# The squared norms of q in four column groups of the array

## The chip, the cores and the metric

The kernel runs on one core of a Trainium2 chip. The time is that of the device for one execution, in microseconds (us). Before the change three executions gave 1066.77, 1068.73 and 4425.39 us; the median, 1068.73 us, is the number that a change is held against.

## What is computed

For x of 8 sequences x 512 tokens x 256 channels the reference computes an attention block and then an expert block. The attention over tokens is the part that the change touches:

```python
def _token_diffusion(x, Wqk, Wv, Wo, tau):        # 16 heads of 16 channels
    qk = (x @ Wqk).reshape(b, n, H, dh).transpose(0, 2, 1, 3)
    v = (x @ Wv).reshape(b, n, H, dh).transpose(0, 2, 1, 3)
    dot = jnp.einsum('bhnd,bhmd->bhnm', qk, qk)
    q2 = jnp.sum(qk * qk, axis=-1)
    logits = (2.0 * dot - q2[..., :, None] - q2[..., None, :]) / math.sqrt(dh)
    attn = jax.nn.softmax(logits * tau, axis=-1)
    return (attn @ v, heads joined) @ Wo
```

A channel attention of the same form on 256 x 256 products follows, then layer norms, and then for each token the two best of 8 experts, each a 256 -> 1024 -> 256 network with a gelu.

## The kernel before

**Stages.** Stage 1 goes through the 8 sequences ("batches", b) one after the other; it does the attention of batch b, and beside it the preparation of batch b+1 ("pre": transposes of the normalized x, q, its norms, v), what follows the attention for batch b-1 ("post": output projection, channel attention) and the routing of batch b-2 ("late"). Stage 2 runs the experts over blocks of gathered rows, stage 3 adds and normalizes.

**Order.** A batch has 16 positions. The tables PRE_AT, POST_AT, LATE_AT, EARLY_AT and FIRST_AT say at which position each step stands; every engine walks the same table (`schedule`) and does its own share of each step. At each position TensorE first does the scores of two heads (line 1001, PS from OPA and OPB, two buffers), then the steps of the table, then a quarter of the products with v (line 984: four products, each into its own 32 partitions of PO). ScalarE does the two exponentials (line 608), then its share of the steps; a unit's scores wait until the exponential of the unit two before is done. At position 5 stands the projection of the last batch (`proj`, line 1064), at position 6 `sq` and `np` with `nf` before them, at position 7 the first transpose of the routing (`z3t0`, line 1140).

**The norms.** The score's two norm terms are rows of the operands OPA and OPB: for each head and token -q2/2 as three bf16 parts. `sq` makes them: SQ (128 channels x 512 tokens for each half m of the channels) is the moving operand of an f32 product with a 0/-0.5 matrix, so that 16 heads x 512 tokens arise in 16 partitions of the PSUM bank PA, summed over the two halves (line 1041). VectorE copies that to NF (`nf`, line 726), which sets the bank free for v, and splits it into the three parts NP (`np`, lines 732 to 738). SyncE stores NP to the DRAM tensor norm_parts by one transfer (`store_norms`, line 386), between the stores of the two halves of q (`store`, line 380). `load_keys` and `load_queries` read q_parts (lines 330 and 338) and then, after a wait for n_stored, norm_parts (lines 332 and 340) into OPA and OPB for each group g of 4 heads; TensorE waits for op_loaded[g] at positions 0, 4, 8 and 12. All these transfers but those of the first group's keys in the first batch, which ScalarE issues, stand in SyncE's one queue, in program order.

Of the kernel before, what the change touches and what calls it, by code (L numbers as in the profile page):

```python
# [11 lines left out]
B, N, D = 8, 512, 256  # L12
H, DH = 16, 16
# [3 lines left out]
P = 128  # L17
# [26 lines left out]
BANK = POST_USES // 2  # L44
LOADS = 16 * 11
PARTS = 16 * 3
SPARE = 8


CONST = {}  # L50
_at = 0
for _name, _width in [("ident", P), ("lower", P), ("ones", P), ("neg_half", P), ("indicator", 2 * H),
                      ("iota8", 4 * NE), ("region", 4 * NE), ("token", B * C), ("steps", NE * STEPS_E),
                      ("before", VE * VE), ("regions", VE), ("expert_steps", VE), ("unit", LEFT),
                      ("offset", LEFT), ("single", 3 * SINGLES), ("lane", 1), ("lanes", 2 * HALVES),
                      ("dump", BLOCKS)]:
    CONST[_name] = (_at, _width)
    _at += _width
# [73 lines left out]
def at_least(eng, sem, value):  # L132

    if not isinstance(value, int) or value > 0:
        eng.wait_ge(sem, value)
# [28 lines left out]
def program(nc, x, weights, vecs, consts, experts1, experts2, out):  # L164
# [11 lines left out]
    with outer:  # L176
# [16 lines left out]
        def const(name):  # L193
            a, w = CONST[name]
            return KT[:, a:a + w]
# [63 lines left out]
        QR = sb("QR", [P, KC, N], f32)  # L259
        QP = sb("QP", [P, KC, 3, N], bf16)  # L260
        SQ = sb("SQ", [P, KC, N], f32)
        NF = sb("NF", [H, 2, N], f32)
        NP = sb("NP", [H, 3, N], bf16)
        ZERO = sb("ZERO", [P, C * ROW], f32)
        OPA = sb("OPA", [KA, 2, 8 * N], bf16)
        OPB = sb("OPB", [KA, 2, 8 * N], bf16)
# [58 lines left out]
        def load_keys(eng, b, g):  # L325

            a, first = operand(OPA, g), g % 2 * 4
            v = qs[g // 2].rearrange("k d h n -> (k d) h n")[:, first:first + 4]
            for at, parts in ((0, 3), (3, 2), (5, 1)):
                eng.dma_start(a[DH * at:DH * (at + parts)], v[0:DH * parts]).then_inc(op_loaded[g], 16)  # L330
            eng.wait_ge(n_stored, 16 * (b + 1))
            eng.dma_start(a[6 * DH:6 * DH + 3], ns[:, 4 * g:4 * g + 4, :]).then_inc(op_loaded[g], 16)

        def load_queries(eng, b, g):

            o, first = operand(OPB, g), g % 2 * 4
            for at, part in ((5, 2), (4, 1), (3, 1), (2, 0), (1, 0), (0, 0)):
                eng.dma_start(o[DH * at:DH * at + DH], qs[g // 2][part][:, first:first + 4]).then_inc(op_loaded[g], 16)
            eng.wait_ge(n_stored, 16 * (b + 1))
            eng.dma_start(o[6 * DH + 3:6 * DH + 6], ns[:, 4 * g:4 * g + 4, :]).then_inc(op_loaded[g], 16)  # L340

        def others_emptied(pe, b):
# [16 lines left out]
        def sync_program(sp):  # L359
            xv = x.rearrange("(b p c) e -> b p c e", p=P, c=C)  # L360
            sp.dma_start(X[:, 0:C, :], xv[0]).then_inc(x_loaded, 16)
            sp.dma_start(VV[:, :], vecs).then_inc(v_loaded, 16)
            sp.dma_start(KT[:, :], consts).then_inc(v_loaded, 16)
            wview = weights.rearrange("p (w k n) -> p w k n", w=6, k=KC)
            sp.dma_start(WA[:, :, :, :], wview[:, 0:2]).then_inc(w_loaded, 16)
            sp.dma_start(WB[:, 1:4, :, :], wview[:, 3:6]).then_inc(w_rest, 16)
            for h in range(H // KC):
                q, g = h % 4, h // 4
                at = 32 * q + DH * g
                sp.dma_start(WB[at:at + DH, 0, :, :], wview[DH * h:DH * h + DH, 2]).then_inc(w_rest, 16)  # L370
            for b in range(1, B):
                sp.dma_start(X[:, C * b:C * b + C, :], xv[b]).then_inc(x_rest, 16)
            sp.wait_ge(setup_pool, 5)

            def store(b, m):
                wait_alone(sp, qp_ready, KC * b + m + 1, alone)
                for g in (2 * m, 2 * m + 1):
                    at_least(sp, op_loaded[g], LOADS * b)
                for k in range(3):
                    sp.dma_start(qs[m][k].rearrange("d h n -> h d n"), QP[:, m, k, :]).then_inc(q_stored[m], 16)  # L380

            def store_norms(b):
                wait_alone(sp, np_ready, b + 1, alone)
                for g in range(GROUPS):
                    at_least(sp, op_loaded[g], LOADS * b)
                sp.dma_start(ns.rearrange("x h n -> h x n"), NP[:, :, :]).then_inc(n_stored, 16)

            def load(b, m):

                wait_alone(sp, q_stored[m], PARTS * (b + 1), alone)  # L390
                at_least(sp, s_full, UNITS * b - UNITS // 2 * (1 - m))
                for g in (2 * m, 2 * m + 1):
                    if not (isinstance(b, int) and b == 0 and g == 0):
                        load_keys(sp, b, g)
                        load_queries(sp, b, g)

            def clear(b):

                sp.dma_start(rows.rearrange("(e b p r) f -> b p e (r f)", e=NE, b=B, p=P)[ds(b, 1)]
                             .rearrange("a p e f -> (a p) e f"),  # L400
                             ZERO[:, :].unsqueeze(1).to_broadcast([P, NE, C * ROW])).then_inc(rows_clear, 16)

            def att(b, par, pos, first):
                if pos == 0:
                    load(b, 1)
                if pos == 9:
                    clear(b)
                if isinstance(b, int) and b == B - 2 and pos == 4:
                    sp.dma_start(ys.rearrange("(p n r) e -> p n (r e)", p=P, r=C),
                                 ZERO[:, 0:C * D].unsqueeze(1).to_broadcast([P, TOK // P // C + DUMPS // C, C * D])).then_inc(choices_clear, 16)  # L410

            do = {"att": att}

            def sq(b, par):
                store(b, 0)
                store_norms(b)
                if isinstance(b, int) and b == 0:
                    sp.wait_ge(q_stored[0], PARTS)
                    load_queries(sp, b, 0)
                store(b, 1)  # L420
                load(b, 0)
            do["sq"] = sq
            return do
# [216 lines left out]
        def vector_program(dve):  # L640
# [82 lines left out]
            def norms(b, par):  # L723

                take(b, 4)
                v.tensor_copy(NF[:, 0, :], PA[0:H, :]).then_inc(pre_free, 1)
            do["nf"] = norms

            def parts(b, par):
                dve.wait_ge(pre_free, PRE_USES * b + 5)  # L730
                at_least(dve, n_stored, 16 * b)
                pre.did(v.tensor_copy(NP[:, 0, :], NF[:, 0, :]))
                pre.wait()
                pre.did(v.tensor_tensor(NF[:, 1, :], NF[:, 0, :], NP[:, 0, :], ALU.subtract))
                pre.wait()
                pre.did(v.tensor_copy(NP[:, 1, :], NF[:, 1, :]))
                pre.wait()
                v.tensor_tensor(NP[:, 2, :], NF[:, 1, :], NP[:, 1, :], ALU.subtract).then_inc(np_ready, 1)
# [203 lines left out]
        def tensor_program(pe):  # L942
# [94 lines left out]
            def sq(b, par):  # L1037
                ps = give(b, 4)
                for m in range(KC):
                    pe.wait_ge(sq_ready, KC * b + m + 1)  # L1040
                    i = t.matmul(ps[0:H, :], const("indicator")[:, H * m:H * m + H], SQ[:, m, :], start=(m == 0), stop=(m == KC - 1))  # L1041
                i.then_inc(pre_full, 1)
            do["sq"] = sq

# [349 lines left out]
def stage2(nc, made, tables, tables_ready, const, rows, ys, experts1, experts2, begun, PB, X, out):  # L1394
# [78 lines left out]
    def sync(sp):  # L1473
        sp.wait_ge(begun["begun_ready"], 1)
        sp.wait_ge(begun["pre_full"], PRE_USES * B)
        for m in range(KC):
            sp.wait_ge(begun["q_stored"][m], PARTS * B)
        sp.wait_ge(begun["n_stored"], 16 * B)
        for t in range(NUNITS):
            if t == BEGUN:  # L1480
                sp.wait_ge(tables_ready, 1)
# [17 lines left out]
    def gpsimd(pool, do):  # L1499
# [3 lines left out]
        def gather_rows(t):  # L1503
            if t == 0:
                pool.wait_ge(begun["begun_ready"], 1)
                pool.wait_ge(begun["pre_full"], PRE_USES * B)
                for m in range(KC):
                    pool.wait_ge(begun["q_stored"][m], PARTS * B)
                pool.wait_ge(begun["n_stored"], 16 * B)
            if t == 1:  # L1510
                pool.wait_ge(begun["rows_clear"], 16 * B)
            if t == BEGUN:
# [62 lines left out]
    def scalar(act, do):  # L1575
# [38 lines left out]
        def unit0(*_):  # L1614
            for m in range(KC):
                act.wait_ge(begun["q_stored"][m], PARTS * B)
            act.wait_ge(begun["n_stored"], 16 * B)
            bias(0)
            for n in range(PIECES):
                first_hi(0, n)  # L1620
            turned(0, 0)
# [302 lines left out]
def constants():  # L1924
# [3 lines left out]
    def put(name, value):  # L1928
        at, w = CONST[name]
        a[:, at:at + w] = np.broadcast_to(value, (P, w))  # L1930
# [3 lines left out]
    put("lower", p < q)  # L1934
    put("ones", 1)
    put("neg_half", np.where(p // CDH == q // CDH, -0.5, 0))
    put("indicator", np.concatenate([np.where(8 * m + p // DH == np.arange(H), -0.5, 0) for m in range(KC)], 1))
    put("iota8", np.tile(np.arange(NE), C))
    put("region", np.tile(np.arange(NE) * TOK, C))
    put("token", (np.arange(B)[None, :, None] * N + p[:, :, None] * C + np.arange(C)).reshape(P, -1))  # L1940
# [53 lines left out]
```

## Time and profile before

| | |
|---|---|
| median of three executions | 1068.73 us |
| lowest, highest | 1066.77, 4425.39 us |
| the profiled execution, first to last instruction | 5397.6 us |
| TensorE busy in it | 5349.5 us, 99% |
| ScalarE, VectorE, GpSimd busy | 766.1, 673.9, 381.4 us |
| f32 products of `sq` (line 1041) | 32 records, 83.5 us |

For the profiled execution the page gives the span, 5397.6 us, and no other time. It is five times as long as the median: in it each product of TensorE took several times what the median execution can have given it, with a granted clock of 1.00 throughout, while instructions of the other engines and transfers look as in any run. So it shows what the work is and in which order it waits, but TensorE's durations are not those of the median execution. An f32 product appears as two records; a busy share of 99% here means that nearly all other work was hidden behind TensorE.

### The profile page before, as it was taken

How to read it: one execution, taken by the hardware profiler on the slowest of the kernel's cores; microseconds unless marked ns; L12 is line 12 of the kernel's file. 1: busy time of each engine (PE TensorE's matmuls, PEld its weight loads, DVE VectorE, ACT ScalarE, POOL GpSimd, SP SyncE). 2: the span in 40 equal slices, each digit the busy share in tenths (PEclk: the TensorE clock that was granted, in tenths of full speed). 3: DMA queues.
4: the chain of work that ended last, by engine and by line, in shares of the span. 5: the costliest groups of instructions: out<-in, count | busy, mean ns of one | idle time of the engine just before them, and what ended most of it. 6: DMA issues, size and time to landing. Idle time of an engine off the chain costs nothing.

```text
span 5397.6 us, 16809 instructions
## 1 busy us (share of the span) xinstructions
PE 5349.5 (99%) x5468; PEld 3157.8 (59%) x5468; DVE 673.9 (12%) x1882; ACT 766.1 (14%) x1125; POOL 381.4 (7%) x347
## 2 busy tenths in 40 slices
PE   9999999999999999999999999999999999999997
PEld 3133334344253442434488788877777777778886
DVE  1001100111101111011111111111111111111112
ACT  1211111111111111111111111111111111111112
POOL 1000000000000000001001111000000000001001
DMA  2101010010100111010000011111100000011112
GB/s 83 47 15 47 13 50 20 3 47 20 50 17 6 47 59 37 21 44 24 25 21 24 17 29 33 28 28 28 28 25 25 25 25 25 23 25 41 41 39 66
DMA packets 57694, 171.10 MB, mean 32 GB/s; under 512 B 10384, under 2 KB 26896, under 8 KB 51728
## 3 DMA queue, kind: packets, MB, share of 16 engines
q1 hardware_dynamic: 38698, 137.99, 7.7%
q0 software_dynamic: 18768, 31.76, 3.1%
q8 instruction: 38, 0.62, 0.0%
q10 hardware_dynamic: 150, 0.41, 0.0%
q14 instruction: 40, 0.33, 0.0%
HBM read 98.55 MB, written 71.57 MB: 32 GB/s over the span
## 4 chain that ended last, share of the span: by engine, by line
PE 99%; POOL 0%; DMA 0%; ACT 0%; DVE 0%; issue 0%; SPq 0%; ACTq 0%; POOLq 0%
PE PH L1765 23%; PE PO L984 13%; PE PS L1001 13%; PE PB L1064 9%; PE PY L1796 7%; PE PY L1801 6%; PE PB L1796 4%; PE PY L1797 4%; PE PA L1051 3%; PE PA L1032 3%; PE PB L1797 2%; PE PT L1776 2%; PE PB L1098 2%; PE PB L1125 2%; PE PA L1041 1%; PE PA L1150 1%
## 5 line engine op out<-in xcount | busy, mean ns | idle before, releaser
L1765 PE MATMUL PH<-XP,W1P 128*128 128x512 f32 (+1 forms) x1104 | 1254.6, 1497 | 0.0
L1765 PEld LDWEIGHTS PH<-XP,W1P 128*128 128x128 f32 x1104 | 919.8, 920 | 310.5 <-issue 310.5
L984 PE MATMUL PO<-E,VA 128*32 128x512 f32 x1024 | 723.2, 2778 | 0.0
L1001 PE MATMUL PS<-OPB,OPA 102*128 102x512 bf16 x512 | 686.0, 1628 | 0.0
L1001 PEld LDWEIGHTS PS<-OPB,OPA 102*128 102x128 bf16 x512 | 101.8, 221 | 879.8 <-issue 879.8
L1796 PE MATMUL PY<-W2P,HP 128*128 128x512 f32 x288 | 501.7, 1742 | 0.0
L608 ACT ACTIVATE E<-PS,VV 128x1024 f32<-128x1024 f32 x256 | 285.5, 1115 | 1116.4 <-PE PS L1001 1116.4
L1064 PE MATMUL PB<-WB,OTN 128*128 128x256 f32 x256 | 344.2, 1707 | 0.0
L1801 PE MATMUL PY<-W2P,HP 128*128 128x256 f32 x480 | 331.9, 1049 | 0.0
L1796 PEld LDWEIGHTS PY<-W2P,HP 128*128 128x128 f32 x288 | 263.2, 914 | 106.8 <-issue 106.8
L1801 PEld LDWEIGHTS PY<-W2P,HP 128*128 128x128 f32 x480 | 323.0, 939 | 3.5 <-issue 3.5
L1064 PEld LDWEIGHTS PB<-WB,OTN 128*128 128x128 f32 x256 | 238.4, 932 | 107.5 <-issue 107.5
L1796 PE MATMUL PB<-W2P,HP 128*128 128x512 f32 x176 | 298.4, 1696 | 0.0
L1797 PE MATMUL PY<-W2P,HP 128*128 128x256 f32 x288 | 297.5, 1033 | 0.0
L1797 PEld LDWEIGHTS PY<-W2P,HP 128*128 128x128 f32 x288 | 264.1, 917 | 0.0
L1607 ACT ACTIVATE PH<-PH,B 128x512 f32<-128x512 f32 (+1 forms) x184 | 107.7, 597 | 1071.9 <-PE PH L1765 1071.8
L1706 DVE TENSOR_TENSOR HP<-PH,HP 128x512 fp32r<-128x512 f32 x156 | 107.9, 692 | 1103.7 <-ACT HP L1612 1103.7
L1598 ACT CAST W2P<-WG 128x512 fp32r<-128x512 f32 x92 | 56.7, 620 | 1124.5 <-PE PB L1797 647.6
L1796 PEld LDWEIGHTS PB<-W2P,HP 128*128 128x128 f32 x176 | 160.2, 910 | 71.1 <-issue 71.1
L1700 DVE TENSOR_TENSOR W2P<-WG,W2P 128x512 fp32r<-128x512 f32 x92 | 63.4, 692 | 1045.8 <-ACT W2P L1598 1045.8
L1533 POOL DMA_INDIRECT choice_rows<-Y,DI x78 | 122.1, 1566 | 993.9 <-DVE Y L1666 974.8
L984 PEld LDWEIGHTS PO<-E,VA 128*32 128x32 f32 x1024 | 29.9, 137 | 264.1 <-issue 263.7
(245 smaller groups left out, 3557.7 us busy)
## 6 DMA issues: line engine op xcount, KB each, us to landing
expert_rows<-ZERO SPq DMA_DIRECT2D x8, 4160.0 KB, 12.0
WG<-experts SPq DMA_DIRECT2D x23, 1152.0 KB, 5.1
WG<-experts SPq DMA_DIRECT2D x23, 1028.0 KB
OPB<-q_parts SPq DMA_DIRECT2D x192, 64.0 KB
q_parts<-QP SPq DMA_DIRECT2D x48, 128.0 KB
OPA<-q_parts SPq DMA_DIRECT2D x31, 192.0 KB
choice_rows<-ZERO SPq DMA_DIRECT2D x1, 5120.0 KB, 14.2
X<-x SPq DMA_DIRECT2D x8, 512.0 KB, 7.5
```

The costliest lines, as they stand in the source:

```text
L608: a.activation(E[:, s % 2, h, :, :], PS[:, u % 2, :, :], ACT.Exp, scale=vec("tau_t")[:, 4 * (s // 2) + h:4 * (s // 2) + h + 1]).then_inc(e ...
L984: i = t.matmul(PO[32 * h:32 * h + 32, :], VA[:, par, 2 * jp + jc, 4 * g + h, :], E[:, s % 2, h, jc, :], start=(jp == 0 and jc == 0), stop= ...
L1001: ins = t.matmul(PS[:, u % 2, jc, :], OPA[0:KA, m, key:key + P], OPB[0:KA, m, hh * N:hh * N + N], start=True, stop=True)
L1032: i = t.matmul(ps[:, :], mat(wqk, k, slice(m * P, m * P + P)), XT[:, k, :], start=(k == 0), stop=(k == KC - 1))
L1051: ins = t.matmul(ps[:, c * D:c * D + D], XT[:, k, cc * P:cc * P + P], mat(wv, k), start=(k == 0), stop=(k == KC - 1))
L1064: ins = t.matmul(ps[:, c * D:c * D + D], lhs[:, k, cc * P:cc * P + P], rhs(k), start=(k == 0), stop=(k == KC - 1))
L1098: i = t.matmul(ps[:, k * P:k * P + P], QC[:, c, k * P:k * P + P], QC[:, c, k * P:k * P + P], start=(c == 0), stop=(c == C - 1))
L1533: g.indirect_dma_start(out=ys, out_offset=IND(ap=DI[:, t % 3, i:i + 1], axis=0), in_=Y[:, t % 2, i, :], in_offset=None, compute_op=ALU.add ...
L1765: last = m.matmul(PH[:, u % BANKS, at:at + w], W1P[:, a, k * HID + c * P:k * HID + c * P + P], XP[:, o, k, 0:w], start=(k == 0 and (a, o) ...
L1796: m.matmul(sums(i), HP[:, 0, at:at + P], W2P[:, c, :, :], start=(c == 0), stop=(c == HC - 1), skip_group_check=True)
L1797: last = m.matmul(sums(i)[:, 0, :], HP[:, 1, at:at + P], W2P[:, c, 0, :], start=False, stop=(c == HC - 1), skip_group_check=True)
L1801: last = m.matmul(PY[:, i, :], HP[:, a, at:at + P], W2P[:, c, o, :], start=(c == 0 and (a, o) == terms[0] and i % 2 == 0), stop=(c == HC - ...
```

## The change

`sq` now makes four f32 products in place of two. Each takes one half m of the channels (8 heads) and one half of the tokens (256), has a stationary operand of 32 columns (8 heads and 24 columns of zeros) and writes to its own 32 partitions of PA, at 32 (2m + half); nothing is summed over m any more, since each head lies in one half. NF and NP become 128 partitions x 256 tokens, of which the first 8 of each 32 hold norms, and are written by the same five VectorE instructions over all 128 partitions. SyncE stores NP by four transfers of 8 partitions x 3 parts x 256 tokens, so n_stored counts 64 for a batch. The loads are as they were. A tensor APART, which nothing uses, keeps the place that NF and NP had for each partition in SBUF. On no engine does an instruction change its place among the others; on TensorE two products become four at the same place, and in SyncE's queue one transfer four.

```diff
+NORM_STORES = 16 * 4
...
-        NF = sb("NF", [H, 2, N], f32)
-        NP = sb("NP", [H, 3, N], bf16)
+        NF = sb("NF", [P, 2, N // 2], f32)
+        NP = sb("NP", [P, 3, N // 2], bf16)
+        sb("APART", [P, 7 * N // 4], f32)
...
-            eng.wait_ge(n_stored, 16 * (b + 1))
+            eng.wait_ge(n_stored, NORM_STORES * (b + 1))
...
-                sp.dma_start(ns.rearrange("x h n -> h x n"), NP[:, :, :]).then_inc(n_stored, 16)
+                for m in range(KC):
+                    for half in range(2):
+                        at = 32 * (2 * m + half)
+                        sp.dma_start(ns[:, H // KC * m:H // KC * (m + 1), N // 2 * half:N // 2 * (half + 1)].rearrange("x h n -> h x n"),
+                                     NP[at:at + H // KC, :, :]).then_inc(n_stored, 16)
...
-                v.tensor_copy(NF[:, 0, :], PA[0:H, :]).then_inc(pre_free, 1)
+                v.tensor_copy(NF[:, 0, :], PA[:, 0:N // 2]).then_inc(pre_free, 1)
...
                 for m in range(KC):
                     pe.wait_ge(sq_ready, KC * b + m + 1)
-                    i = t.matmul(ps[0:H, :], const("indicator")[:, H * m:H * m + H], SQ[:, m, :], start=(m == 0), stop=(m == KC - 1))
+                    for half in range(2):
+                        at = 32 * (2 * m + half)
+                        i = t.matmul(ps[at:at + 32, 0:N // 2], const("indicator"), SQ[:, m, N // 2 * half:N // 2 * (half + 1)],
+                                     start=True, stop=True)
                 i.then_inc(pre_full, 1)
...
-    put("indicator", np.concatenate([np.where(8 * m + p // DH == np.arange(H), -0.5, 0) for m in range(KC)], 1))
+    put("indicator", np.where(p // DH == np.arange(32), -0.5, 0))
```

## Rows read from the trace of the kernel before

**Rows 1.** The page: the span, and busy time of each engine.
```profile
span 5397.6 us, 16809 instructions
PE 5349.5 (99%) x5468; PEld 3157.8 (59%) x5468; DVE 673.9 (12%) x1882; ACT 766.1 (14%) x1125; POOL 381.4 (7%) x347
```
**Rows 2.** Busy time by stretch, one batch of stage 1; clock, DMA share, GB/s last.
```profile
core 0: us, PE busy (x) PEld busy (x) DVE busy (x) ACT busy (x) POOL busy (x), PEclk, DMA share, GB/s
1055.40:1399.80 344.40, 344.40 (x350) 138.37 (x349) 38.79 (x136) 50.70 (x61) 15.28 (x17) 1.00 0.09 28
```
**Rows 3.** Groups of instructions by form: count, busy us, mean ns, idle before.
```profile
L984 PE MATMUL PO<-E,VA 128*32 128x512 f32 x1024 | 723.2, 2778 | 0.0
L1041 PE MATMUL PA<-SQ,KT 128*16 128x512 f32 x32 | 83.5, 2867 | 1.7 <-ACT QP L544 1.7
```
**Rows 4.** The chain of waits, positions 5 to 7: start, us, what.
```profile
1074.04 2.56 PE PB L1064 x2
1076.59 5.29 PE PO L984 x4
1081.88 5.29 PE PS L1001 x4
1087.17 7.40 PE PA L1041 x3
1094.57 2.56 PE PO L984
1097.13 0.42 PE PA L1041
1097.55 5.29 PE PO L984 x2
1102.84 5.29 PE PS L1001 x4
```
**Rows 5.** ScalarE in order of time, positions 5 to 7: start, us, idle before.
```profile
1081.94 0.59 ACT L616 COPY OT<-PO 128x512 f32<-128x512 f32 x1 [25.36 <-PE PO L984]
1087.21 1.11 ACT L608 ACTIVATE E<-PS,VV 128x1024 f32<-128x1024 f32 x1 [1.44 <-PE PS L1001]
1105.62 1.12 ACT L608 ACTIVATE E<-PS,VV 128x1024 f32<-128x1024 f32 x1 [17.29 <-PE PS L1001]
```
**Rows 6.** ScalarE's copies of x at position 4, by form.
```profile
L553 ACT ACTIVATE X<-X,SM 128x256 f32 x16 | 8.3, 592 | 0.0
```
**Rows 7.** Instructions of NF and NP: ns min/median/max, first and last start.
```profile
L726 DVE COPY NF<-PA x8: 677/678/679, 58.5 to 2130.7; 16x512 f32<-16x512 f32 x8
L732 DVE CAST NP<-NF x8: 406/406/415, 59.2 to 2132.6; 16x512 bf16<-16x512 f32 x8
L734 DVE TENSOR_TENSOR NF<-NF,NP x8: 678/680/680, 59.7 to 2133.1; 16x512 f32<-16x512 f32 x8
```
**Rows 8.** VectorE groups by form, nearest to the new shapes.
```profile
L717 DVE CAST QP<-QR 128x512 bf16<-128x512 f32 x16 | 6.8, 427 | 0.5
L796 DVE COPY GS<-PB 128x256 f32<-128x256 f32 x8 | 3.4, 425 | 191.3 <-PE PB L1098 191.3
```
**Rows 9.** SyncE's issues in order of time: start, us; one batch.
```profile
1102.01 0.35 SPq L386 DMA_DIRECT2D norm_parts<-NP  x1
1103.71 1.84 SPq L380 DMA_DIRECT2D q_parts<-QP  x3
1117.82 0.30 SPq L340 DMA_DIRECT2D OPB<-norm_parts  x1
```
**Rows 10.** TensorE in order of time: the next batch's first scores.
```profile
1294.11 5.36 PE L1001 MATMUL PS<-OPB,OPA 102*128 102x512 bf16 x4
```
**Rows 11.** Instructions of norm_parts: issues, and time to landing.
```profile
DMA to landing us min/median/max: 1.7/1.7/1.8
```
**Rows 12.** SyncE's issues in order of time, before the first scores.
```profile
61.61 0.35 SPq L386 DMA_DIRECT2D norm_parts<-NP  x1
62.01 2.73 SPq L338 DMA_DIRECT2D OPB<-q_parts  x6
```
**Rows 13.** VectorE in order of time, position 5.
```profile
1079.51 1.38 DVE L862 TENSOR_SCALAR PAY<-X,MV,SM 128x256 f32 x4
```

More of the change, by code:

```diff
@@ L51 @@
 _at = 0
-for _name, _width in [("ident", P), ("lower", P), ("ones", P), ("neg_half", P), ("indicator", 2 * H),
+for _name, _width in [("ident", P), ("lower", P), ("ones", P), ("neg_half", P), ("indicator", 32),
                       ("iota8", 4 * NE), ("region", 4 * NE), ("token", B * C), ("steps", NE * STEPS_E),
@@ L338, in load_queries @@
                 eng.dma_start(o[DH * at:DH * at + DH], qs[g // 2][part][:, first:first + 4]).then_inc(op_loaded[g], 16)
-            eng.wait_ge(n_stored, 16 * (b + 1))
+            eng.wait_ge(n_stored, NORM_STORES * (b + 1))
             eng.dma_start(o[6 * DH + 3:6 * DH + 6], ns[:, 4 * g:4 * g + 4, :]).then_inc(op_loaded[g], 16)
@@ L730, in parts @@
                 dve.wait_ge(pre_free, PRE_USES * b + 5)
-                at_least(dve, n_stored, 16 * b)
+                at_least(dve, n_stored, NORM_STORES * b)
                 pre.did(v.tensor_copy(NP[:, 0, :], NF[:, 0, :]))
@@ L1477, in sync @@
             sp.wait_ge(begun["q_stored"][m], PARTS * B)
-        sp.wait_ge(begun["n_stored"], 16 * B)
+        sp.wait_ge(begun["n_stored"], NORM_STORES * B)
         for t in range(NUNITS):
@@ L1508, in gather_rows @@
                     pool.wait_ge(begun["q_stored"][m], PARTS * B)
-                pool.wait_ge(begun["n_stored"], 16 * B)
+                pool.wait_ge(begun["n_stored"], NORM_STORES * B)
             if t == 1:
@@ L1616, in unit0 @@
                 act.wait_ge(begun["q_stored"][m], PARTS * B)
-            act.wait_ge(begun["n_stored"], 16 * B)
+            act.wait_ge(begun["n_stored"], NORM_STORES * B)
             bias(0)
```

## The prediction, as it was made before the change ran

> **What bounds the kernel now.** I read the page first. TensorE is busy 5349.5 of 5397.6 us, so 48.1 us of the profiled execution have no TensorE work in them; ScalarE has 766.1 and VectorE 673.9 us [rows 1]. The median execution takes 1068.73 us, a fifth of that. So two clocks are in play: TensorE's work costs s microseconds in the median execution for each profiled one, and everything else costs what the trace says. A ceiling for s: if the 48.1 us stay and TensorE never waits more than it does here, s = (1068.7 - 48.1) / 5349.5 = 0.191. It must be lower, since with TensorE that fast other engines set the pace in places. Position 4 shows it: ScalarE has two exponentials of 1.11 us [rows 5] and four copies of x, 16 records in 8.3 us, so 2.1 us for four [rows 6], 4.3 us in all, against TensorE's two groups of 5.29 profiled us [rows 4], 2.0 us at s = 0.191. That is 2.3 us in one position of 16, and my estimate is three times as much for a batch, some 7 us or 56 us over eight, which alone brings s to 0.180; waits at the joints of the stages, hidden in the trace by slow products, come on top. I take s = 0.17, where the waits of the median execution are 1068.7 - 909.4 = 159 us. Below 0.15 they would be 266 us, a quarter of the run, for which I find no place. The bounds are 0.15 and 0.191.
>
> In one batch of stage 1 TensorE works 344.4 profiled us, 58.5 us at s = 0.17, ScalarE 50.7 and VectorE 38.8 us; the granted clock is 1.00, its upper level, 2.4 GHz [rows 2]. TensorE leads, but not by much, so the question is whether its work at position 6 is on the path. The Trainium skill ("TensorE: Matmul & The Clock Gate", "Back-to-back issue gap") gives a product of N columns N/2.4 ns, plus 2.5 ns; for the 512 columns of a score product, of which four take 5.29 us in the chain, that is 0.216 us and s would be 0.163, within my bounds; by it the same working gives a saving of some 8 us in place of 9. No run here yet shows TensorE at that pace.
>
> **TensorE's part.** The chain of waits at positions 5 to 7 reads: products with v 5.29, scores 5.29, `sq` and the products with v together from 1087.17 to 1102.84, scores 5.29 [rows 4]. Of these 15.67 us the products with v take 5.29, as everywhere, so `sq` costs 10.38: four records of 2.6 us in column group 0, one after the other. The one v-record pulled ahead in between, at 1094.57, belongs to other column groups and gains nothing, since group 0 still has its two records to do.
>
> After the change each product is two records of half the columns, 1.30 profiled us each. Whether four run side by side is shown by line 984: its records last 2778 ns each [rows 3], and eight of them, four heads in four column groups, take 5.29 us, the time of two. So four products of half the length take two records' time, 2.6 us, and the saving is 10.38 - 2.6 = 7.8 us a batch, 62 us over eight in the profiled state. In the median execution that is 7.8 x 0.17 = 1.33 us a batch (1.17 to 1.49 by the bounds of s). The Trainium skill ("TensorE: Matmul & The Clock Gate", Part 3) speaks against so full a gain: measured speedups fall short of the tile count, 3.07 times for four row tiles and 2.38 for three column tiles. By it the four would cost 10.38 / 3.07 = 3.4 profiled us and the saving would be 0.14 us less a batch; the v-products here show the full factor, so I keep that.
>
> **What of it is on the path.** I lay out positions 5 to 7 at s = 0.17, from the end of `proj`. TensorE: products with v to 0.90, scores of position 6 to 1.80, `sq` to 3.56, products with v to 4.46, first scores of position 7 to 4.91 (28.9 profiled us, 1076.59 to 1105.5). ScalarE: OT must wait for the v-products, 0.90, and takes 0.59 [rows 5], then the two exponentials of position 6, 2.23 us: free at 3.72. So it idles 1.19 us until 4.91 before its next exponential (in the trace the same gap reads 17.29 us [rows 5]). With `sq` shorter by 1.33 us the scores are there at 3.58, before ScalarE is free. From there to position 8 ScalarE has work without a gap (copies of the routing and of x2 beside the exponentials) and sets the pace, so the batch gains the gap, 1.19 us, and TensorE waits for the remaining 0.14. At s = 0.191 the gap is 1.69 and the whole 1.49 arrives; at 0.15 only 4.34 - 3.61 = 0.73 does. This happens for 7 batches, whose `sq` stands beside an attention: 7 x 1.19 = 8.3 us (5.1 to 10.4).
>
> What is late next: `z3t0` at position 7 needs the four instructions that end at 1080.89 [rows 13], 4.3 us after the end of `proj`, and TensorE comes there at 4.1 instead of 5.4. That is 0.2 us of wait for TensorE, and ScalarE wants the result only after its two exponentials, so I cost it at nothing; without that cover it would be 0.2 x 6 = 1.2 us.
>
> **VectorE's part.** The five instructions of NF and NP take 0.68, 0.41, 0.68, 0.41, 0.68, in sum 2.86 us, for 512 elements in 16 partitions [rows 7]. The nearest rows for 256 elements in 128 partitions are a copy out of PSUM of 425 ns, and for the casts 427 ns at 512 elements [rows 8], which half the length brings to something between 0.2 and 0.43; I take 0.25. In sum 3 x 0.425 + 2 x 0.25 = 1.78, so 1.1 us less a batch (0.7 to 1.2). VectorE is busy 38.8 us of a batch of about 60, and what stands behind these five, the split of q for the next batch, is wanted half a batch later. I cost it at nothing in the 7 batches.
>
> **SyncE's part.** Three transfers more, each an issue of 0.35 us like the present one [rows 9] (up to 0.61, as the stores of q, three in 1.84 us, cost): +1.05 us a batch in its queue, ahead of the second store of q and the loads for the next batch. In the trace the last of these loads is issued at 1118.1 and first used at 1294.1 [rows 9, 10]: 176 profiled us, 30 us at s = 0.17, of which 1.05 is nothing. The loads run after the same scores in either kernel, so their start hardly moves. The transfers land in 1.7 us [rows 11] and run side by side. Cost nothing in the 7 batches; if that cover were gone, 8 x 1.05 = 8.4 us.
>
> **The first batch** has no such cover: `sq`, NF, NP, the store, the loads of the first group and the first scores follow each other. TensorE gives 1.33, VectorE 1.1, SyncE takes 1.05 back; the wait for the norms' landing is hidden, before and after, behind the six loads of 2.73 us that are issued meanwhile [rows 12]. The net is 1.4 us, if no other chain (v, or the keys that ScalarE issues) ends last; bounds 0 and 1.9; I take half, 0.7.
>
> **Sum.** 8.3 + 0.7 = 9.0 us: 1068.7 - 9.0 = 1059.7. Against the profiled execution itself the sum would be 62 us, to about 5335, were it taken again in that state.
>
> **The rivals.** (a) ScalarE sets the pace of stage 1 throughout, and TensorE only waits less: for it, 50.7 against 58.5 us a batch [rows 2], near enough that a chain alternating between both may run on ScalarE at position 6 as well; against it, the long projection at position 5, after which ScalarE has run dry. Nothing is gained but the first batch: 1066.5 to 1069. (b) The four products don't run side by side, since all four read the same tile SQ and each needs its own weights; then TensorE's work is as before, columns for columns, and only VectorE's 1.1 us remain in the first batch: 1067 to 1069. Rows 3 and 4 speak against it. (c) The gain is larger: NF is ready sooner and VectorE has 1.1 us less before the post-attention chain goes on to position 8; if that chain, not ScalarE, paces positions 7 and 8, up to 2.4 us a batch: 1068.7 - 7 x 2.4 = 1051.9. (d) Slower: SyncE's queue. If in the median execution the loads of OPA and OPB end last before the first scores of a half, the 1.05 us stand in the path of each batch and hide all that TensorE saves: 1068.7 + 8.4 = 1077.1. It decides once the 30 us of slack fall below the 10 us of issues and 2 of landing; the trace says three times too far. (e) Something that the rows don't name, by over 2% to either side.
>
> **How the numbers follow.** The forecast, 1055 to 1063.5, gets 0.58; a half gain up to rival (a), 0.22 with it; (b) 0.05; (c) 0.07; (d) 0.04; (e) 0.04. The likeliest time is 1059.5, and the range that leaves out (d), (e) and the lower part of (c) is 1053 to 1070. A measurement of this kernel tells about 2% from no change, 21 us. All named cases lie within that: same 0.95, faster 0.03 and slower 0.02, from (e) and the extremes of (c).
>
> **What would show it.** In a profile of the changed kernel: eight records of line 1049 in place of four, starting nearly together in fours; between the scores of positions 6 and 7 a stretch of 7.9 profiled us in place of 15.7; NF and NP at 0.42 and 0.25 us; four issues of 0.35 us; ScalarE's idle before the first exponential of position 7 shorter by 7.8 profiled us. If the changed kernel's profile is of a quick execution, ScalarE idles nowhere between the end of OT at position 5 and x2 at position 8, and TensorE's wait before scores is for exponentials. The prediction is wrong if the four records follow each other, if SyncE's loads end last before scores, or if TensorE has waits at position 6 already.

## The result

Six executions of the changed kernel took 1056.18 to 1060.57 us, median 1059.35; six of the kernel before 1063.11 to 4425.39, median 1067.38. The ratio, in which the 4425.39 us execution has no part, is 0.9926 with a 95% interval of 0.9906 to 0.9947: 7.9 us faster (5.7 to 10.0), a difference of under 2%. The prediction said 1059.5 us, a gain of 9.0.

This time the profiled execution is one that answers to the median: 1059.99 us, of which the span is 1058.2. The page begins:

```profile
span 1058.2 us, 16897 instructions
PE 964.4 (91%) x5500; PEld 658.0 (62%) x5500; DVE 667.6 (63%) x1882; ACT 732.0 (69%) x1125; POOL 402.9 (38%) x347
```

Against [rows 1] only TensorE's busy time is of another size, 964.4 us for 5349.5, and ScalarE and VectorE, 14 and 12% busy there, are now 69 and 63%. The groups of the norm products and of the products with v (count, busy us, mean ns, idle before), which answer to [rows 3]:

```profile
L1049 PE MATMUL PA<-SQ,KT 128*32 128x256 f32 x64 | 5.1, 391 | 1.7 <-ACT QP L550 1.7
L990 PE MATMUL PO<-E,VA 128*32 128x512 f32 x1024 | 138.4, 613 | 0.0
```

Positions 5 to 7 of a batch with a routing beside it, TensorE in order of time (start, us), answer to [rows 4]:

```profile
149.11 3.62 PE L1073 MATMUL PB<-WB,OTN 128*128 128x256 f32 x16
152.66 1.07 PE L990 MATMUL PO<-E,VA 128*32 128x512 f32 x8
153.66 1.04 PE L1007 MATMUL PS<-OPB,OPA 102*128 102x512 bf16 x4
154.63 0.64 PE L1049 MATMUL PA<-SQ,KT 128*32 128x256 f32 x8
155.08 1.04 PE L990 MATMUL PO<-E,VA 128*32 128x512 f32 x8
156.06 1.08 PE L1007 MATMUL PS<-OPB,OPA 102*128 102x512 bf16 x4
157.59 0.65 PE L1149 MATMUL PA<-KT,PAY 128*128 128x128 f32 x4 [0.46 <-DVE NF L732]
```

From start to next start the norm products take 0.45 us. The last row is something that the prediction did not have: the routing's transpose z3t0 waits for NF. ScalarE in the same stretch, the answer to [rows 5]:

```profile
153.87 0.58 ACT L622 COPY OT<-PO 128x512 f32<-128x512 f32 x1 [1.30 <-PE PO L990]
154.35 2.12 ACT L614 ACTIVATE E<-PS,VV 128x1024 f32<-128x1024 f32 x2
156.70 2.12 ACT L614 ACTIVATE E<-PS,VV 128x1024 f32<-128x1024 f32 x2 [0.22 <-PE PS L1007]
159.81 2.12 ACT L614 ACTIVATE E<-PS,VV 128x1024 f32<-128x1024 f32 x2 [0.52 <-PE PS L1007]
```

VectorE (start, us): NF and NP have the new lengths, the answer to [rows 7], and NF stands right behind chan_norm (line 868), the answer to [rows 13].

```profile
155.74 1.39 DVE L868 TENSOR_SCALAR PAY<-X,MV,SM 128x256 f32 x4
157.04 0.41 DVE L732 COPY NF<-PA 128x256 f32<-128x256 f32 x1
158.67 0.28 DVE L738 CAST NP<-NF 128x256 bf16<-128x256 f32 x1
158.98 0.43 DVE L740 TENSOR_TENSOR NF<-NF,NP 128x256 f32<-128x256 f32 x1
```

What these rows can't tell is how the kernel before looked at this pace. So the first run was its profile.

### The profile page after: what moved, and what is told of

Its sections match the earlier page's. It is cut to its first block, busy times and chain, and to the rows that moved or that the text cites. A ratio compares the mean times of both kernels' runs of the same rounds, so it can differ in the third digit from the quotient of the medians.

```text
span 1058.2 us, 16897 instructions
## 1 busy us (share of the span) xinstructions
PE 964.4 (91%) x5500; PEld 658.0 (62%) x5500; DVE 667.6 (63%) x1882; ACT 732.0 (69%) x1125; POOL 402.9 (38%) x347
## 4 chain that ended last, share of the span: by engine, by line
PE 68%; DVE 14%; ACT 6%; issue 5%; DMA 4%; POOL 3%; SPq 0%; ACTq 0%; DVEq 0%; POOLq 0%
PE PH L1774 16%; PE PS L1007 8%; PE PO L990 8%; PE PB L1073 7%; PE PY L1805 5%; PE PB L1805 4%; ACT E L614 3%; PE PY L1810 3%; PE PY L1806 2%; PE PA L1038 2%; PE PA L1060 2%; PE PB L1806 2%; DVE HP L1715 2%; PE PT L1785 1%; PE PB L1107 1%
## 5 line engine op out<-in xcount | busy, mean ns | idle before, releaser
L1774 PE MATMUL PH<-XP,W1P 128*128 128x512 f32 (+1 forms) x1104 | 231.9, 368 | 10.6 <-DVE HP L1715 6.6
L1774 PEld LDWEIGHTS PH<-XP,W1P 128*128 128x128 f32 x1104 | 184.5, 192 | 51.8 <-DVE HP L1715 10.5
L1007 PE MATMUL PS<-OPB,OPA 102*128 102x512 bf16 x512 | 140.6, 389 | 12.9 <-ACT E L614 7.1
L990 PE MATMUL PO<-E,VA 128*32 128x512 f32 x1024 | 138.4, 613 | 0.0
L1805 PE MATMUL PY<-W2P,HP 128*128 128x512 f32 x288 | 108.4, 406 | 2.0 <-DVE Y L1675 2.0
L1621 ACT CAST HP<-PH 128x512 fp32r<-128x512 f32 x156 | 91.6, 587 | 4.9
L1528 POOL DMA_INDIRECT XG<-expert_rows,RI x78 | 81.4, 1044 | 27.9 <-issue 24.4
L1806 PE MATMUL PY<-W2P,HP 128*128 128x256 f32 x288 | 80.5, 280 | 0.0
L1805 PE MATMUL PB<-W2P,HP 128*128 128x512 f32 x176 | 65.4, 395 | 0.0
L1805 PEld LDWEIGHTS PY<-W2P,HP 128*128 128x128 f32 x288 | 54.1, 188 | 14.9 <-DVE Y L1675 3.7
L1810 PE MATMUL PY<-W2P,HP 128*128 128x256 f32 x480 | 62.2, 287 | 0.0
```

The lines of the kernel that those rows point to most:

```text
L990: i = t.matmul(PO[32 * h:32 * h + 32, :], VA[:, par, 2 * jp + jc, 4 * g + h, :], E[:, s % 2, h, jc, :], start=(jp == 0 and jc == 0), stop= ...
L1007: ins = t.matmul(PS[:, u % 2, jc, :], OPA[0:KA, m, key:key + P], OPB[0:KA, m, hh * N:hh * N + N], start=True, stop=True)
L1528: g.indirect_dma_start(out=XG[:, t % 2, i, :], out_offset=None, in_=rows, in_offset=IND(ap=RI[:, b // HALVES, b % HALVES:b % HALVES + 1], ...
L1621: a.copy(region(0, j), PH[:, u % BANKS, :]).then_inc(h_hi, 1)
L1774: last = m.matmul(PH[:, u % BANKS, at:at + w], W1P[:, a, k * HID + c * P:k * HID + c * P + P], XP[:, o, k, 0:w], start=(k == 0 and (a, o) ...
L1805: m.matmul(sums(i), HP[:, 0, at:at + P], W2P[:, c, :, :], start=(c == 0), stop=(c == HC - 1), skip_group_check=True)
```

## The experiments

Each ratio is against the kernel before on the same chip, with its 95% interval. The batches are compared by two lengths of the profiles: from the start of the projection at position 5 to that of the product group at position 9 (5 to 9), and from position 5 to position 5 of the next batch (5 to 5).

**The kernel before, again.** 

> The kernel before, unchanged, for a profile of an execution that answers to the median, and as the null of the comparison. Expected by every theory: 1064 to 1069 us, ratio 1.000 within 0.002. The profile settles what the first profile could not: whether ScalarE has the gap of about 1.2 us before the first exponential of position 7 that the prediction worked out (theory T1: 1.0 to 1.5 us, and TensorE busy without a gap from the projection at position 5 to the scores of position 7, about 1.7 us for the norm products); or (theory T2) VectorE's work ends last before the routing's transpose at position 7, so that TensorE waits there already.

Measured: 1068.43 us, ratio 0.9999 (0.9976 to 1.0022); span of the profile 1061.8 us. TensorE, ScalarE and VectorE at positions 5 to 7:

```profile
149.84 3.62 PE L1064 MATMUL PB<-WB,OTN 128*128 128x256 f32 x16
155.35 1.46 PE L1041 MATMUL PA<-SQ,KT 128*16 128x512 f32 x3
156.65 0.59 PE L1041 MATMUL PA<-SQ,KT 128*16 128x512 f32 x1
158.03 1.04 PE L1001 MATMUL PS<-OPB,OPA 102*128 102x512 bf16 x4
158.91 0.60 PE L1140 MATMUL PA<-KT,PAY 128*128 128x128 f32 x4
158.68 2.12 ACT L608 ACTIVATE E<-PS,VV 128x1024 f32<-128x1024 f32 x2 [1.48 <-PE PS L1001]
156.46 1.38 DVE L862 TENSOR_SCALAR PAY<-X,MV,SM 128x256 f32 x4
157.77 0.67 DVE L726 COPY NF<-PA 16x512 f32<-16x512 f32 x1
```

The norm products and the products with v take 2.68 us together (155.35 to 158.03), in the changed kernel 1.43 (154.63 to 156.06): 1.25 us less. ScalarE's gap ahead of position 7 was 1.48 us and is 0.22. Both are as T1 has them. But NF ends at 158.44, 0.47 us before TensorE comes to z3t0 at 158.91. With TensorE 1.25 us sooner and NF only some 0.3, that reserve turns into a wait. The lengths:

| | before | changed |
|---|---|---|
| first scores to position 5 of batch 1 | 60.52 | 59.26 |
| 5 to 5, batch 1, no routing beside it | 59.87 | 58.66 |
| 5 to 9, batch 2, with a routing | 14.89 | 14.26 |
| 5 to 5, mean of batches 2 to 4 | 62.47 | 61.82 |
| 5 to 5, batches 5 and 6 | 62.53, 59.46 | 61.79, 58.75 |

So the two batches without a routing gained 1.26 and 1.21 us, the five with one 0.62 to 0.74 each, in sum 5.9.

**Only TensorE's part undone** (edit against the changed kernel).

```diff
-                for m in range(KC):
-                    pe.wait_ge(sq_ready, KC * b + m + 1)
-                    for half in range(2):
...
+                for again in range(4):
+                    for m in range(KC):
+                        if again == 0:
+                            pe.wait_ge(sq_ready, KC * b + m + 1)
+                        for half in range(2):
...
```

> The changed kernel, but the round of four norm products is done four times over, so that TensorE's time for them is again that of before (4 x 0.43 = 1.7 us) while VectorE's shorter instructions and SyncE's four stores stay. T1 (the gain is TensorE's): back to nearly the time before, 1064 to 1068 us, ratio 0.997 to 1.001, since only the first batch keeps VectorE's 1.1 us less the 1.05 us of SyncE. T2 (the gain is that of VectorE's shorter NF and NP): it stays at 1059 to 1061, ratio 0.993. Half and half would give 1062 to 1064.

Measured: 1065.15 us, ratio 0.9973 (0.9952 to 0.9993). Its batches are those of the kernel before: 59.91 for batch 1, 5 to 9 in 14.94, 5 to 5 in 62.52. So in stage 1 the whole gain hangs on TensorE's products, as T1 said; VectorE's shorter instructions alone give nothing there. The 2.9 us (0.7 to 5.1) by which it times below the kernel before is not in its profile, whose span is 1062.3 against 1061.8, and stays unexplained. From its ratio to that of the changed kernel on the same chip (0.9927, below) it is some 5 us, against the 5.9 of the profiles.

**Only VectorE's part undone** (against the changed kernel).

```diff
-        NF = sb("NF", [P, 2, N // 2], f32)
-        NP = sb("NP", [P, 3, N // 2], bf16)
-        sb("APART", [P, 7 * N // 4], f32)
+        NF = sb("NF", [P, 2, N], f32)
+        NP = sb("NP", [P, 3, N], bf16)
...
-                                     NP[at:at + H // KC, :, :]).then_inc(n_stored, 16)
+                                     NP[at:at + H // KC, :, 0:N // 2]).then_inc(n_stored, 16)
...
-                v.tensor_copy(NF[:, 0, :], PA[:, 0:N // 2]).then_inc(pre_free, 1)
+                v.tensor_copy(NF[:, 0, :], PA[:, :]).then_inc(pre_free, 1)
```

> The changed kernel, but NF and NP hold 512 elements in each partition and VectorE's five instructions run over all of them (half of it left over from earlier contents and never stored), so that they take 0.68 and 0.43 us again. T1: the gain stays but for 0.27 us in each batch with a routing transpose behind NF and 1.1 us in the first: 1060 to 1062, ratio 0.993 to 0.996. T2: the gain goes, 1065 to 1068, ratio 0.998 to 1.001.

Measured: 1062.46 us, ratio 0.9937 (0.9908 to 0.9966), in T1's range. Batch 1 takes 58.68 as in the changed kernel, but 5 to 9 with a routing is 14.52 in place of 14.26. Those 0.26 us are the longer copy of NF, straight in the path: once TensorE is quicker, z3t0 hangs on it, and its wait is 0.72 us for 0.46.

**Only SyncE's part** (against the kernel before).

```diff
-                sp.dma_start(ns.rearrange("x h n -> h x n"), NP[:, :, :]).then_inc(n_stored, 16)
+                for h in range(0, H, 4):
+                    sp.dma_start(ns[:, h:h + 4, :].rearrange("x h n -> h x n"), NP[h:h + 4, :, :]).then_inc(n_stored, 16)
...
```

> The kernel before with the store of the norms cut in four transfers of four heads each, the rest as it was: the price of SyncE's part alone. As predicted: 1.05 us in the first batch at most, nothing in the others, so plus 0 to 1 us, ratio 1.000 to 1.001. Rival (d), SyncE's queue in the path of each batch: plus 8 us, ratio 1.008.

Measured: 1068.96 us, ratio 0.9999 (0.9979 to 1.0018). Rival (d) falls: three more issues cost nothing that can be measured. The four transfers are cut by heads here and not as in the changed kernel, but the run with the norm products done four times over had the changed kernel's own four, and its batches were at most 0.05 us longer.

**The changed kernel, again.** 

> The changed kernel, unchanged, timed on the same chip as the next three. Expected by every theory: ratio 0.991 to 0.995, a batch with a routing beside it shorter by 0.6 to 0.7 us between the projection at position 5 and that product group at position 9 than in the kernel before, one without routing by 1.2 us.

Measured: 1060.86 us, ratio 0.9927 (0.9899 to 0.9956). 5 to 9: 14.26; batch 1: 58.68; 5 to 5: 61.82. These lengths repeat to 0.02 us.

**The routing one position later, in three kernels.** The edit for the first and third, against the changed kernel and the kernel before; the second has `13: ['prefix']`.

```diff
-LATE_AT = {0: ['chan'], 1: ['chan_add'], 4: ['chan_stats'], 5: ['chan_norm'], 7: ['z3t0'], 8: ['z3t1'], 9: ['logits'], 10: ['soft'],
-           11: ['top'], 13: ['prefix']}
+LATE_AT = {0: ['chan'], 1: ['chan_add'], 4: ['chan_stats'], 5: ['chan_norm'], 8: ['z3t0'], 9: ['z3t1'], 10: ['logits'], 11: ['soft'],
+           12: ['top'], 14: ['prefix']}
```

> The changed kernel with the routing's TensorE steps one position later (z3t0 8, z3t1 9, logits 10, soft 11, top 12, prefix 14). Theory T4: what is missing in the batches with a routing is the wait of TensorE at position 7 for the bank that NF's copy sets free (0.46 us, behind the four instructions of chan_norm), since in the changed kernel TensorE comes there 1.3 us sooner. Then these batches gain 0.4 to 0.6 us more, 5 to 6 of them, so 2 to 3 us: ratio 0.990 to 0.991. Rival T5: ScalarE or the wait for the product group at position 9 takes it back anyway, or the later prefix delays the product with v at position 14: no change against the changed kernel, or up to 3 us slower.

> As the one before, but prefix stays at position 13, one position behind top instead of two. T4: the same gain at position 7, less up to 1 us a batch if TensorE then waits for the one-hot of top (in the changed kernel it waits 0.51 us there already): ratio 0.990 to 0.995. Against the one before it tells what the distance of top and prefix costs.

> The kernel before with the routing one position later, as in e6. T4: there TensorE comes to position 7 after NF is copied and has no wait, so the shift brings nothing: ratio 0.999 to 1.001. If the shift helps by itself, whatever sq costs, it shows here too: 0.997 to 0.998.

| | ratio (interval) | 5 to 9 | 5 to 5 |
|---|---|---|---|
| before | 0.9999 (0.9976 to 1.0022) | 14.89 | 62.47 |
| before, routing later, prefix at 14 | 1.0025 (1.0002 to 1.0047) | 14.73 | 63.13 |
| changed | 0.9927 (0.9899 to 0.9956) | 14.26 | 61.82 |
| changed, routing later, prefix at 14 | 0.9951 (0.9929 to 0.9974) | 13.48 | 61.87 |
| changed, routing later, prefix at 13 | 0.9924 (0.9896 to 0.9953) | 13.48 | 61.53 |

Between positions 5 and 9 T4 holds: the shift gives the changed kernel 0.78 us, the kernel before 0.16. The 0.62 us between the two are what this batch had missed, 1.25 less 0.63. (The wait of 0.46 us is counted from the end of a record, and records overlap. From start to start, z3t0 comes 1.53 us after the scores, 156.06 to 157.59, which take 0.88 where nothing waits: 0.65 us late.) But the steps that are now later take it back behind position 9: all of it with prefix at 14, as T5 had it, and more than half with prefix at 13, where a batch is 0.29 us shorter. T4's ratio for the first, 0.990 to 0.991, was missed, and the kernel before, a batch of which gets 0.66 us longer, times a little slower with the shift (1.0025). In the total time the shift shows no gain.

**The norm products at position 4** (against the kernel before; then against the changed kernel).

```diff
-PRE_AT = {0: ['xt0'], 1: ['xt1'], 2: ['qk0'], 3: ['qk1'], 4: ['split0'], 6: ['sq', 'np'], 7: ['split1'], 14: ['v0'], 15: ['v1']}
+PRE_AT = {0: ['xt0'], 1: ['xt1'], 2: ['qk0'], 3: ['qk1'], 4: ['split0', 'sq'], 6: ['np'], 7: ['split1'], 14: ['v0'], 15: ['v1']}
-FIRST_AT = {6: ['nf']}
+FIRST_AT = {5: ['nf']}
```

> The kernel before, with its two long norm products, but sq moved from position 6 to position 4 and nf from 6 to 5; np stays at 6. Theory T6: what the products cost is a matter of where they stand. At position 4 ScalarE has 4.3 us of work and TensorE 2.1, so the 1.73 us of the products fit beside it, and position 6 loses them; then this kernel gains about what the change gained, 1.2 us in a batch without routing and 0.6 to 0.9 in one with it, ratio 0.992 to 0.995, without column groups. Rival T7: sq waits at position 4 for SQ from GpSimd, which comes about 2 us after the scores, so TensorE is late for the scores of position 5 and the projection: ratio 0.998 to 1.003.

> The changed kernel with the same move. T6: the products' 0.45 us leave position 6 as well and NF is copied before the projection's additions, so the routing's transpose waits for chan_norm alone: 0.3 to 0.5 us a batch less than the changed kernel, ratio 0.989 to 0.992. T7: the wait for SQ costs more than that: 0.993 to 0.997.

> The one before with the routing's steps later as in e7 (z3t0 8, z3t1 9, logits 10, soft 11, top 12, prefix 13). T6: position 7 has no wait left either way, so another 0.2 to 0.4 us a batch, ratio 0.987 to 0.991, the best of all. T7, or the routing's later steps taking it back behind position 9 as in e6 and e7: 0.991 to 0.995.

Measured: 1068.26, 1059.16 and 1058.26 us, ratios 1.0018 (0.9992 to 1.0043), 0.992 (0.9891 to 0.9949) and 0.9916 (0.9886 to 0.9946). T6 is wrong for the long products. In the kernel before, moved to position 4, they shorten 5 to 9 by 0.87 us (14.02), and lengthen the stretch from position 0 (the product group with WE, also line 1064) to position 5 by 1.26 (19.58 for 18.32). T7 had the time, but not the reason, since TensorE did not wait for SQ:

```profile
147.72 1.04 PE L1001 MATMUL PS<-OPB,OPA 102*128 102x512 bf16 x4
148.69 1.46 PE L1041 MATMUL PA<-SQ,KT 128*16 128x512 f32 x3
151.37 1.04 PE L1001 MATMUL PS<-OPB,OPA 102*128 102x512 bf16 x4
152.24 3.62 PE L1064 MATMUL PB<-WB,OTN 128*128 128x256 f32 x16
157.00 0.59 ACT L616 COPY OT<-PO 128x512 f32<-128x512 f32 x1 [2.56 <-PE PO L984]
```

The room that I had seen is ScalarE's, not TensorE's: TensorE waited only 0.24 us ahead of position 5. It runs ahead there, the projection starts later by whatever stands before it, and ScalarE pays at the copy OT, where its idle is 2.56 us and was 1.30. With the short products the move costs nothing and gives a little: 5 to 9 takes 14.02 us for 14.26, and a batch 61.59. In this kernel NF is copied long before, and z3t0 waits for the last instruction of chan_norm alone:

```profile
156.98 0.65 PE L1149 MATMUL PA<-KT,PAY 128*128 128x128 f32 x4 [0.22 <-DVE PAY L868]
159.20 2.12 ACT L614 ACTIVATE E<-PS,VV 128x1024 f32<-128x1024 f32 x2 [0.61 <-PE PS L1007]
```

So of the 0.46 us of wait the bank was 0.24, and 0.22 is chan_norm. With the routing later too a batch takes 61.26, as short as any here; yet both times are those of the changed kernel within their intervals, and the second misses T6's 0.987 to 0.991. The profiles show a longer wait in these two: at the end of stage 1 TensorE waits for the first rows gathered for the experts 4.57 us before, 4.76 and 4.38 in the changed kernel, but 9.13 and 8.76 here. The move is not shown to be its cause. The kernel before with four stores, whose batches are those of the kernel before, waits 8.24 us, and in all three the gathered rows land late, 6.02 to 6.54 us after the issue; in the kernel before and with four stores:

```profile
502.33 3.02 DMA XG<-expert_rows,RI
505.14 6.02 DMA XG<-expert_rows,RI
```

Why they land late in some profiles was not pursued.

**No wait in the last batch** (edit against the last of these three).

```diff
-LAST_AT = {0: ['chan'], 1: ['chan_add'], 2: ['chan_stats'], 3: ['chan_norm'], 6: ['z3t0', 'z3t1'], 7: ['logits'], 8: ['soft', 'top'],
-           9: ['prefix'], 10: ['begin']}
+LAST_AT = {0: ['chan'], 1: ['chan_add'], 2: ['chan_stats'], 3: ['chan_norm'], 6: ['z3t0'], 7: ['z3t1'], 8: ['logits'], 9: ['soft', 'top'],
+           10: ['prefix'], 11: ['begin']}
```

> The kernel of e11 and, in the last batch of stage 1, the routing's steps at positions 6 (z3t0), 7 (z3t1), 8 (logits), 9 (soft, top), 10 (prefix), 11 (begin) in place of 6, 6, 7, 8, 9, 10. In all eleven profiles TensorE waits 1.97 us there between z3t0 and z3t1 for ScalarE's copy Z3T, and in five of them its granted clock then falls to 0.53 for 3.4 us, which makes the time from position 5 to position 9 of this batch 19.1 us in place of 17.55. Theory T8: without that wait the 1.97 us go, at least in part (1 to 2 us), and the clock stays up in every execution (0.7 us more on average over executions): ratio 0.988 to 0.991, and 15.6 to 16.6 us between those positions. Rival T9: ScalarE sets the pace of this batch, so only the place of the wait changes: ratio 0.991 to 0.993, 17 us or more.

Measured: 1059.94 us, ratio 0.993 (0.9904 to 0.9956). Positions 5 to 9 of that batch take 15.07 us, even less than T8 said, and the total does not move. The wait for the gathered rows is 9.76 us here: the stretch ends with them and with the steps that lead to them, not with TensorE. The edit has put those steps one position later: GpSimd's first transfer of rows for the experts (expert_rows) starts 26.4 us after position 5, where the kernel before needs 24.8. So T8 is right on the wait and wrong on what it is worth.

```profile
502.39 1.09 PE L1785 MATMUL PT<-KT,XG 128*128 128x128 f32 x4 [9.76 <-DMA XG<-expert_rows,RI]
```

None of the variants of the changed kernel that move a step (ratios 0.9916 to 0.9951) is told from it by its time, so none beats it.

## Why the prediction came out

**The scale s.** Taken as 0.17, bounds 0.15 and 0.191. A group of four score products took 5.29 us in the first profile and takes 0.88 from start to next start in the second one of the same kernel (158.03 to 158.91): 0.166. By the Trainium skill ("TensorE: Matmul & The Clock Gate", "Back-to-back issue gap"), whose formula gave 0.216 us a product and s = 0.163, the trace agrees, with 0.22 us.

**TensorE's part.** Predicted 1.33 us a batch, measured 1.25; the norm products went from 1.70 us (2.68 less the 0.98 of the products with v) to 0.45, a factor of 3.8. The Trainium skill's measured factors for packed products ("TensorE: Matmul & The Clock Gate", Part 3), 3.07 for four row tiles, would have left 0.55 us, an estimate; the trace, with 0.45, stands nearer to the full four. Rival (b) falls with it.

**What is on the path.** ScalarE's gap was put at 1.19 us and was 1.48 before. The step held in the two batches without a routing, which gained 1.26 and 1.21. But ScalarE was not to idle any more, and it still does, 0.22 us ahead of position 7: the gap was larger than all that TensorE saved, so TensorE's whole 1.25 arrives.

**What is late next: here the prediction failed.** It costed the new wait at z3t0 at nothing in five of the seven batches. It saw chan_norm, 0.2 us late, and took ScalarE's two exponentials for its cover. The 0.2 was right (0.22 measured where nothing else holds z3t0), but the cover isn't there: the scores of position 8 stand behind z3t0 on TensorE, they come late, and ScalarE idles 0.52 us for them, 0.61 in the kernel with the 0.22, and not at all in the kernel before. And the transpose needs the bank PA as well, which NF's copy sets free, and that copy stands behind chan_norm in VectorE's order; it makes the wait 0.46 us. These batches gained 0.62 to 0.74 us instead of 1.19. The term was 8.3 us and measured 5.9. For the same reason it was wrong to put VectorE's part at nothing in these batches: the shorter NF is worth 0.26 us in each of the five (14.52 against 14.26), but only where TensorE's part is there too.

**The first batch.** Put at 0.7 us of gain, it gave none. From the norm products to the first scores it takes 11.28 us before and 11.46 and 11.22 in the two profiles of the changed kernel. SyncE in the changed kernel:

```profile
20.00 2.00 SPq L382 DMA_DIRECT2D q_parts<-QP  x3
22.53 1.35 SPq L391 DMA_DIRECT2D norm_parts<-NP  x4
24.70 2.63 SPq L340 DMA_DIRECT2D OPB<-q_parts  x6
```

The four stores are issued by 23.88, but the loads begin at 24.70: they wait for q itself, stored from 20.00 on. From the chain that ended last, in the kernel before (the first line) and in the changed one:

```profile
23.20 3.58 DMA norm_parts<-NP
21.43 3.26 DMA q_parts<-QP
27.38 3.77 DMA OPB<-norm_parts
```

In the kernel before the scores hang on the norms, in the changed one on q. The prediction allowed for this ("if no other chain ends last"), but thought of v and of the keys, not of q. It also had the norms' store land in 1.7 us, hidden behind the loads. In the kernel before it takes 3.58, and the load of norm_parts that ScalarE issues waits for it until 26.80, 2.4 us behind its other loads.

**VectorE's and SyncE's terms** were right in size as far as the instructions go: 1.84 us for VectorE's five (predicted 1.78), 1.35 us for SyncE's four issues, and nothing for SyncE in the time.

**The sum.** The profiles show 5.9 us in stage 1 where 9.0 was predicted: two of the terms were too large by 3.1 us together. The timed difference is 7.9 (5.7 to 10.0), so the 5.9 lies inside it. That the median hit the predicted one to 0.2 us is luck in good part: the timing shows 2 us more than the profiles do, and the kernel before, taken at 1068.73 us, came out at 1067.38 with three more executions. The difference of 2 us between timing and profile is open. It is not in stage 1's batches, which repeat to a few hundredths. The spans of the two profiles, 1061.8 and 1058.2 us, differ by 3.6 only, and 1.6 us of what is missing there is the fall of the clock in the last batch that is told below. Whether the 2 us have to do with the 2.9 us by which the products done four times over timed below the kernel before is not shown.

**The rivals.** (a) would have left every batch but the first as it was; they gained, and the first did not. (c) wanted 2.4 us a batch. (b) and (d) have fallen above.

## What to carry to other kernels

A shorter step on the busiest engine pays in full only up to the reserve of what the next instructions wait for: look for every semaphore that they wait for, the release of a bank or a buffer too, and subtract. Work on another engine covers such a wait only if what that engine needs next does not stand behind it. Room beside work is not a property of a position but of an engine: that ScalarE has more to do there doesn't mean that TensorE, which runs ahead, can be loaded for free. And a step shortened on one engine can make a neighbour's instruction count that was hidden before, so undoing each part of a change singly tells more than adding them up.

## What the runs showed of the hardware

In the first profile of the kernel before, four score products of 512 columns took 5.29 us, in all others 0.88, with a granted clock of 1.00, the upper level of 2.4 GHz, in both [rows 2]. So a granted clock of 1.00 doesn't vouch for TensorE's pace, and the length of a known product has to be looked at too. The other engines' instructions had their usual lengths, which let the scale be bounded.

In the last batch of stage 1 TensorE waits 1.97 us between z3t0 and z3t1, in the kernel before as in the changed one. In five of the twelve profiles at this pace that have this wait, both of the changed kernel and that of the kernel before with four stores among them and not that of the kernel before itself, the granted clock then falls to its lower level, 1.2 GHz, for 3.4 us or longer, and positions 5 to 9 take 19.0 to 21.9 us in place of 17.55. Stretches behind the wait, of the changed kernel and of the one with VectorE's part undone (us, PE, PEld, DVE, ACT, POOL, granted clock, DMA):

```profile
463.70:467.10 3.40, 3.40 (x14) 0.93 (x13) 1.38 (x4) 1.11 (x2) 0.42 (x1) 0.53 0.00 0
```

```profile
464.50:467.90 3.40, 3.40 (x28) 2.12 (x27) 1.38 (x4) 2.28 (x3) 0.44 (x1) 1.00 0.00 0
```

Fourteen products' records against 28 in the same time. In the last run, which has no such wait there, the clock doesn't fall. The fall comes in some profiles and not in others of kernels that are alike at this place, so it has to be taken out before two profiles are compared.
